# A memset of 320 floats in place of 256 behind each of GpSimd's indirect DMAs

## The edit

The constant REST, the number of floats per partition that each of these memsets writes up to slot 70, is 320 in place of 256. The memsets into rep, from slot 71 on, take a whole tile of 80 floats and don't depend on it.

```diff
 EARLY = 12
 AHEAD = EARLY + 8
-REST = 256
+REST = 320
 PACED = SLOTS + 13
```

## What the kernel has to compute

```python
def _L0_cond_ref(x, u, v, b, W, fc_bias):           # x (16, 512, 512), rank 16
    z1 = jnp.einsum('bfi,bir->bfr', x, v[:, 0]) / inch
    z = jnp.einsum('bfr,bor->bfo', z1, u[:, 0]) / r
    y = jnp.einsum('bfi,oi->bfo', x, W) + fc_bias + z + b
    return jax.nn.gelu(y, approximate=False)

def _L0_ffn_ref(x, w_router, b_router, w1, b1, w2, b2):   # 16 blocks of 128, the best 4 of each row
    prob = jax.nn.softmax(xf @ w_router + b_router, axis=-1)
    _, idx = jax.lax.top_k(prob, TOP_K)
    mask = (idx[:, :, None] == jnp.arange(N_BLOCKS)[None, None, :]).any(axis=1)
    h = jax.nn.relu(jnp.einsum('nd,ebd->neb', xf, w1b) + b1b[None])
    y = jnp.einsum('neb,ebd,ne->nd', h, w2b, mask)
    return (y + b2[None, :]).reshape(orig_shape)

x = x + _L0_ffn_ref(_L0_cond_ref(...), ...)
```

## Baseline

| | |
|---|---|
| median of 3 runs | 1108.63 us (1107.62 to 1114.77) |
| the profiled execution | 1110.57 us, span 1108.8 us |
| busy: PE, DVE, ACT, POOL | 860.5, 829.9, 575.9, 710.3 us |
| granted TensorE clock, mean | 0.892 of full speed |
| indirect DMAs on POOL: xg<-grow L528, yt<-ys L548 | 224 of 1003 ns, 218 of 1070 ns on average |
| chain that ended last | PE 58%, DMA 14%, POOL 12%, DVE 9%, issue 4% |

### One profiled run, no edit

How to read it: one execution, slowest core, us unless ns; L and a number is a source line. 1 busy time by engine, 2 the same in 40 slices (tenths; PEclk the granted TensorE clock), 3 DMA queues, 4 the chain that set the end, 5 groups by cost and what they waited for, 6 DMA issues and landing times.

```text
span 1108.8 us, 18682 instructions
## 1 busy us (share of the span) xinstructions
PE 860.5 (78%) x4940; PEld 680.0 (61%) x4940; DVE 829.9 (75%) x2028; ACT 575.9 (52%) x1061; POOL 710.3 (64%) x1039
## 2 busy tenths in 40 slices
PE   8999998999999999999999898999999900000000
PEld 6776776777777777777777676788888800000000
DVE  4565566677676867777679896779998769888787
ACT  5555555766576676667667675767667600000000
POOL 1488888888888888888888888755555620000000
PEclk9999998999999999999999898999999955555555
DMA  6699778988999899899788878999987799999999
GB/s 191 232 353 324 249 271 348 311 301 301 313 311 319 296 311 313 305 307 322 267 295 326 313 269 307 323 324 348 313 278 251 234 358 421 424 433 428 428 427 377
DMA packets 103240, 355.39 MB, mean 321 GB/s; under 512 B 29833, under 2 KB 29833, under 8 KB 92384
## 3 DMA queue, kind: packets, MB, share of 16 engines
q1 hardware_dynamic: 59616, 217.22, 56.6%
q0 software_dynamic: 43424, 136.89, 31.4%
q10 hardware_dynamic: 96, 0.10, 0.0%
HBM read 200.47 MB, written 169.65 MB: 334 GB/s over the span
## 4 chain that ended last, share of the span: by engine, by line
PE 58%; DMA 14%; POOL 12%; DVE 9%; issue 4%; ACT 2%; ACTq 1%; DVEq 0%; SPq 0%; POOLq 0%
PE hid L1287 12%; PE yps L1320 12%; PE lay L1166 10%; DMA w2l<-yt 9%; PE trn L1272 8%; POOL xg L528 8%; PE hid L1292 6%; DVE stx L1018 3%; POOL w2l L512 3%; PE trn L1187 2%; DMA outT<-ys 2%; PE hid L1152 2%; PE lay L1320 2%; DVE ys L1025 1%; DMA yt<-ys,ids 1%
## 5 line engine op out<-in xcount | busy, mean ns | idle before, releaser
L548 POOL DMA_INDIRECT yt<-ys,ids x218 | 233.3, 1070 | 68.0 <-issue 33.6
L528 POOL DMA_INDIRECT xg<-grow,ix x224 | 224.6, 1003 | 71.3 <-issue 36.0
L803 DVE TENSOR_TENSOR gsb<-trn,gsb 128x512 fp32r<-128x512 f32 x239 | 160.7, 687 | 116.5 <-ACT gsb L628 115.9
L1166 PE MATMUL lay<-w2l,xs 128*128 128x512 f32 x768 | 190.6, 397 | 0.0
L1166 PEld LDWEIGHTS lay<-w2l,xs 128*128 128x128 f32 x768 | 142.0, 189 | 29.6
L1272 PE MATMUL trn<-idf,gr 128*128 128x128 f32 x956 | 146.8, 277 | 4.4 <-DMA tabi<-table 2.3
L628 ACT ACTIVATE gsb<-trn 128x512 fp32r<-128x512 f32 x239 | 142.6, 597 | 8.3 <-PE trn L1272 8.0
L1272 PEld LDWEIGHTS trn<-idf,gr 128*128 128x128 f32 x956 | 116.8, 142 | 40.8 <-DVE gsb L803 12.9
L512 POOL MEMSET w2l<- 128x256 f32 x412 | 139.6, 339 | 0.1
L1287 PE MATMUL hid<-gsb,w1c 128*128 128x512 f32 (+1 forms) x576 | 134.3, 376 | 5.1 <-ACT gsb L628 3.9
L656 ACT ACTIVATE hv<-hid,b1c 128x512 f32<-128x512 f32 (+1 forms) x94 | 52.7, 585 | 133.5 <-PE hid L1292 129.4
(11 more groups left out here) (229 smaller groups left out, 1714.1 us busy)
## 6 DMA issues: line engine op xcount, KB each, us to landing
gr<-xg SPq DMA_DIRECT2D x49, 1056.0 KB
xs<-yt SPq DMA_DIRECT2D x16, 2048.0 KB, 19.6
w2l<-yt SPq DMA_DIRECT2D x15, 2048.0 KB, 19.6
gr<-xg SPq DMA_DIRECT2D x45, 528.0 KB
stx<-xT SPq DMA_DIRECT2D x64, 256.0 KB, 4.2
outT<-ys SPq DMA_DIRECT2D x31, 512.0 KB, 20.5
xg<-xrow SPq DMA_DIRECT2D x16, 528.0 KB, 6.2
w2f<-xrow SPq DMA_DIRECT2D x16, 512.0 KB, 12.4
```

The lines of the kernel that those rows point to most:

```text
L528: pool.indirect_dma_start(out=xg, out_offset=bass.IndirectOffsetOnAxis(ap=ix[:, row_buffer(b), q, k:k + 1], axis=0), in_=grows[row_buffer( ...
L548: pool.indirect_dma_start(out=yt, out_offset=bass.IndirectOffsetOnAxis(ap=ids[:, j % 8, c:c + 1], axis=0), in_=yss[result_buffer(j)][:, c, ...
L803: dve.tensor_tensor(gsb[:, :, LO, c * P:(c + 1) * P], turned[TURN_BANK[n]][:, :].rearrange("p (k t) -> p k t", k=KC), gsb[:, :, HI, c * P: ...
L1166: pe.matmul(lay[s % 2][:, :], xs[:, b % 2, k, h, cols], wls[:, k, a, :], start=(k == 0 and a == HI and h == HI), stop=False)
```

## On the chip

Run time went up by 1.8%.

The changed kernel takes 1130.37 us (median of 10 runs, 1126.15 to 1133.98). The kernel before, run again beside it, took 1111.89 us (median of 10 runs, 1105.67 to 1114.77). The ratio is 1.0175, 95% interval 1.0151 to 1.0199. The profiled execution has a span of 1128.7 us where before had 1108.8, 19.9 us more.

A forecast was written before the change was run, and what follows sets the result against it. GpSimd, without reserve beside TensorE, was taken to bound the kernel: 385 pairs x 0.050 = 19 us, plus 1 us, on 1108.6 gives 1128.6; less a little absorbed, 1127 us, 8 times in 10 between 1116 and 1136.

The forecast's parts named there:

- Point 1: GpSimd, 200 to 550 us: its indirect DMAs wait only for issue, 0.2 us at most, so it just keeps step with TensorE.
- Point 2: Memsets into w2l: 64 more floats cost about 50 ns each, 21 us of new GpSimd work over 412.
- Point 3: End of GpSimd's stretch, 40 to 624 us: moves by 19 us, 1 us more behind it; nothing idle gives 20 us back.
- Point 4: First 80 pairs on GpSimd: counted like all others, at 0.050 us each; the rival put them at 4 us or less.
- The forecast's strongest one: Longer memsets replace indirect DMAs' waits for their own queue; only the first 80 pairs show, 1111 us; within 1% had 0.17.

## Review

### Why the prediction of 1127 us was right

It said slower by some 18 us, between 1116 and 1136; measured were 1130.37 us, a ratio of 1.0175 (1.0151 to 1.0199). Nearly all of the 3.4 us over the forecast are in the kernel before: 1108.63 us in the three runs known then, 1111.89 in the ten beside the changed kernel.

**The cause.** GpSimd's own queue of indirect DMA, memset and issue gap is full from 40 us to about 660 us, and the longer memset (392 ns in place of 339) makes each of its rounds about 0.05 us longer; GpSimd has hardly any waits for data that could shrink instead (2.3 us between 60 and 600 us before). The same indirect DMA starts 4.4 us later at the 81st, 13.1 us at the 241st and 20.6 us at the 401st, and the execution ends 19.9 us later.

**Point 1, GpSimd has no reserve though its busy share is under 0.9: right.** The prediction read this from GpSimd's waits. In the kernel before it was busy for 133.86 of 150 us between 400 and 550 us and TensorE for all 150. What gave GpSimd away: between 200 and 550 us its DMAs waited 36.2 us in gaps of issue of 0.2 us at most, and only 1.9 us for anything else. With the change TensorE's busy time there falls to 143.78 us and GpSimd's stays at 134.18. With the memset at 192 floats in place of 256, GpSimd waits 20.3 us for results of ScalarE between 60 and 600 us, TensorE is busy for all of the 150 us, and the kernel takes 0.9894 of before (0.9854 to 0.9934): 22 us less of memsets gain about 12 us. So the two engines were close to balance, and slowing GpSimd costs nearly its full time while quickening it pays less.

**Point 2, the size of a step: nearly right.** From the 256- and the 80-float memset the prediction had 50 ns for 64 floats; measured were 53 ns (339 to 392), 22.0 us for all 412.

**Point 3, the time comes out at the end: right, with small returns.** GpSimd's time over the whole span, before and after: memsets 22.0 us more, sends (yt<-ys, stx and grow) 306.3 and 301.3 us, scatters 256.0 and 257.3, idle time ahead of them 183.6 and 185.0; in sum 19.7 us more against 19.9 us of span. The prediction allowed for a little absorbed in shorter indirect DMAs; the sends were 5.0 us shorter, and that and the larger step about cancel, which is luck in the number. That the longer memset shortened the sends isn't shown: with 192 floats they took 298.9 us, less still.

**Point 4, the first 80 DMAs cost 4 us: not seen in the time.** The prediction counted every round alike, and its chain ran along GpSimd from the first scatters on. With only those 80 memsets at 320 floats the ratio was 1.0013 (0.9991 to 1.0035). GpSimd's lag did arrive (measured from its first scatter, 4.7 us at the 81st DMA and 4.4 us at the 401st), but 2.3 us of TensorE's lag went between 660 and 682 us, where the profiled execution before had the lower clock for longer (0.83 against 0.91 granted between 660 and 680 us). Over all executions the two kernels have the same mean clock, 0.895, so why the 4 us are missing from the median stays open. That nothing idle could give the time back was thus true of the 20 us and not of these 4. With all the other 332 memsets at 320 and these 80 at 256 the ratio was 1.0119 (1.0076 to 1.0163), so most of the loss comes from behind the first 80.

**The rivals.** The forecast's strongest one, in which the longer memset only replaces waits of the indirect DMAs and 4 us or less shows, is wrong: 19.9 us show, and the most that it can claim is the 5.0 us by which the sends were shorter. That the memset might do harm by what it writes is ruled out: on 64 partitions in place of 128 it takes the same 392 ns, and the kernel is 1.0155 (1.0106 to 1.0204) of before, which holds the 1.0175 of the whole change.

**How the lag reaches TensorE.** ScalarE must wait for a scatter to land before it writes new rows into the buffer. That wait rose from 37.0 to 82.2 us between 200 and 600 us, and the TensorE work that needs ScalarE's later instructions waits with it: 7.0 us between 200 and 600 us until ScalarE has emptied a bank of transposed rows (into stx), where before it had no such wait. So TensorE falls back in jumps (3.8 us late at 229 us of the kernel before, 8.7 at 265, 17.5 at 533) while GpSimd's lag grows evenly. Behind the last rows the sends' result buffers do the same; a transfer of sent results, 5.31 us long, stands at 683.59 us in the changed kernel's chain.

### What to carry to other kernels

Judge whether an engine is full by what ends its idle time, not by its busy share: GpSimd at 89% with almost nothing but issue gaps of 0.16 us between its instructions was full, and 53 ns more on each of its 412 rounds cost 20 us. Where two engines run at the same pace, a change to one is not symmetric: 64 floats more cost 1.75% (1.51 to 1.99), 64 floats fewer gained 1.06% (0.66 to 1.46). The lag of such an engine is best read by matching the nth instruction of the two traces; a delay that grows evenly points to a cost in each round, while an engine that is held up through buffers, as TensorE here, falls back in jumps.

### What the runs showed of the hardware

A GpSimd memset takes the same time on 64 and on 128 partitions (392 ns for 320 floats each), and goes by the floats per partition: 285, 339 and 392 ns for 192, 256 and 320, about 0.84 ns each. Behind the first 80 scatters, before the first send, it took 12 ns less than later: 329 against 341 ns for 256 floats, 383 against 395 for 320. The Trainium skill's page "GPSIMD Engine Reference" (section 2, Architecture) says that all cores get the same instruction and each works on its own 16 partitions, 128 lanes in all; that agrees with the equal 392 ns. An indirect DMA of 128 rows holds GpSimd for 0.97 to 0.98 us in about 60% of the cases. The mean of the sends from ys was 1070 ns with 256 floats throughout, 1056 with 320 behind the first 80 scatters alone, 1052 with 320 throughout, 1044 with 320 behind all but the first 80 and 1036 with 192, so it doesn't follow the length of the memset.
